# Degrees, column sums and chunk 6's features moved between feed-forward and neighbour sums

## The edit

The degrees are turned in two halves, one ahead of the last turn of the residual and one behind it. The column sums multiply with one column of ones in place of 128, and ScalarE spreads the result over 128 columns as it copies it. Chunk 6's features are made between the two halves of chunk 7's second feed-forward product, and VectorE adds chunk 7's second residual behind its work on chunk 6's features.

```diff
-            nc.scalar.activation(csT[0:HID, :], ps[0:HID, B_OUT, 0:P], ACT.Copy).then_inc(cs_copied, 1)
+            nc.scalar.activation(csT[0:HID, :], ps[0:HID, B_OUT, 0:1].to_broadcast([HID, P]), ACT.Copy).then_inc(cs_copied, 1)
...
-                second_sum(i)
+                if i + 1 < NC:
+                    second_sum(i)
                 if i >= 1:
                     hidden(i - 1)
                     hidden_range(i - 1)
                     row_scores(i - 1)
+            second_sum(NC - 1)
             hidden(NC - 1)
             hidden_range(NC - 1)
             largest()
...
-            def ff2(c):
+            def ff2(c, begin=0, end=SUB):
                 pe.wait_ge(gelu_made, NM * c + NM)
                 if c >= 1:
                     pe.wait_ge(x2_made, c)
-                for s in range(SUB):
+                for s in range(begin, end):
...
-                last.then_inc(ff2_done, 1)
+                if end == SUB:
+                    last.then_inc(ff2_done, 1)
...
-                ff2(i)
                 if i + 1 < NC:
+                    ff2(i)
                     turn_h2(i + 1)
-                if i >= 1:
+                if 1 <= i < NC - 1:
                     hidden(i - 1)
+            ff2(NC - 1, 0, 2)
+            hidden(NC - 2)
+            ff2(NC - 1, 2, SUB)
...
-                    last = nc.tensor.matmul(ps[0:HID, B_OUT, 0:P], hsum[:, s, :], onesf,
+                    last = nc.tensor.matmul(ps[0:HID, B_OUT, 0:1], hsum[:, s, :], onesf[:, 0:1],
                                             start=s == 0, stop=s == SUB - 1)
...
-            def degrees():
+            def degrees(begin, end):
                 pe.wait_ge(counts_in, 16)
                 pe.wait_ge(h2T_made, NC)
-                for s in range(SUB):
+                for s in range(begin, end):
...
-                last.then_inc(deg_done, 1)
+                if end == SUB:
+                    last.then_inc(deg_done, 1)
...
             pe.wait_ge(gelu_made, NM * NC)
             pe.wait_ge(x1_made, NC)
+            degrees(0, 2)
             turn_x2(NC - 1)
+            degrees(2, SUB)
             hidden(NC - 1)
             turn_range()
             spread_top()
             column_sums()
-            degrees()
             sums(0, 0, HALF)
```

## The program it belongs to

```python
# layer 0
h = layer_norm(x, g1, be1); q, k, v = split(h @ w_qkv)
attn = softmax(where(adj != 0, q @ k.T * SCALE, -inf))      # per head
x = x + (attn @ v) @ w_proj + b_proj
x = x + gelu(layer_norm(x, g2, be2) @ w1 + b1) @ w2 + b2
# layer 1
h = x @ Wt.T + bt                                           # features, 64 wide
s = leaky_relu(h @ Wa.T + ba, 0.2)
w = softmax(where(adj > 0, s, -9e15), axis=1)
y = x + (w @ h) @ Wp.T + bp
out = gamma * (y - mean(y)) * rsqrt(var(y) + EPS) + beta
```

## Baseline

| | |
|---|---|
| Time, median of 3 runs | 1210.74 us (1210.43 to 1210.86) |
| Profiled execution, its own time | 1212.64 us |
| Span of that execution | 1210.8 us |
| TensorE busy in the span | 1136.3 us (94%) |
| VectorE, ScalarE, GpSimd busy | 1094.9, 1054.4, 926.9 us |
| Last second residual (L543, VectorE), start and duration | 1123.10, 0.69 us |
| Last turn (L747, TensorE), start | 1124.51 us |
| Last features (L772, TensorE), start and duration | 1125.83, 1.11 us |
| First neighbour sum (L821), start | 1134.02 us |

### Its profile

How to read it: one execution, slowest core, us unless ns; L and a number is a source line. 1 busy time by engine, 2 the same in 40 slices (tenths; PEclk the granted TensorE clock), 3 DMA queues, 4 the chain that set the end, 5 groups by cost and what they waited for, 6 DMA issues and landing times.

```text
span 1210.8 us, 31138 instructions
## 1 busy us (share of the span) xinstructions
PE 1136.3 (94%) x11554; PEld 317.8 (26%) x11554; DVE 1094.9 (90%) x1580; ACT 1054.4 (87%) x1210; POOL 926.9 (77%) x993
## 2 busy tenths in 40 slices
PE   5888899999999999999999999999999999899896
PEld 2222221111211112111211111121121112477554
DVE  6888989999999999999999999999999999675576
ACT  4999999999999999999999999999999999333200
POOL 5677668999999999999998878888888887453111
PEclk8999999999999999999999999999999999899898
DMA  5131123433333333333333333333333332536251
GB/s 158 54 105 53 50 83 111 121 90 88 106 89 89 88 106 89 89 88 106 89 89 88 106 89 89 89 106 90 88 89 106 89 89 70 145 111 272 76 169 38
DMA packets 45599, 119.21 MB, mean 98 GB/s; under 512 B 8609, under 2 KB 22754, under 8 KB 35202
## 3 DMA queue, kind: packets, MB, share of 16 engines
q1 hardware_dynamic: 32130, 98.39, 25.6%
q0 software_dynamic: 9216, 16.78, 7.4%
q10 hardware_dynamic: 4096, 1.97, 0.6%
HBM read 93.92 MB, written 23.20 MB: 97 GB/s over the span
## 4 chain that ended last, share of the span: by engine, by line
ACT 66%; PE 17%; issue 10%; DVE 6%; POOL 1%; DVEq 0%; DMA 0%; POOLq 0%; ACTq 0%
ACT probs L1310 37%; ACT probs L1304 26%; PE ps L821 4%; DVE probs L1429 3%; PE ps L1622 3%; PE ps L764 2%; PE ps L755 2%; PE ps L1539 1%; DVE acc_sb L1439 1%; PE ps L1534 1%; PE ps L872 1%; PE ps L772 1%; PE ps L835 1%; PE ps L728 1%; PE ps L1647 1%
## 5 line engine op out<-in xcount | busy, mean ns | idle before, releaser
L1429 DVE SCALAR_TENSOR_TENSOR probs<-m,ps 128x512 f32<-128x512 bf16 (+1 forms) x1024 | 924.0, 951 | 33.2 <-PE ps L1622 15.4
L1310 ACT ACTIVATE probs<-probs 128x1536 f32<-128x1536 f32 x512 | 839.0, 1639 | 0.9
L1198 POOL TENSOR_TENSOR probs<-probs,m 128x512 f32<-128x512 f32 x512 | 596.6, 1166 | 143.6 <-ACT probs L1304 93.9
L1647 PE MATMUL ps<-probs,v_sb 128*17 128x512 f32 x4096 | 537.0, 597 | 0.0
L1622 PE MATMUL ps<-kq 32*128 32x512 bf16 x6144 | 425.0, 379 | 44.0 <-DVE probs L1429 19.6
L1304 ACT ACTIVATE probs<-ps 128x512 f32<-128x512 f32 x512 | 382.0, 746 | 8.0 <-PE ps L1622 6.9
L1622 PEld LDWEIGHTS ps<-kq 32*128 32x128 bf16 x6144 | 116.1, 92 | 554.7 <-ACT probs L1304 423.1
L1185 POOL TENSOR_SCALAR m<-adj_in 128x512 bf16<-128x512 int32 x256 | 157.2, 614 | 0.0
L1647 PEld LDWEIGHTS ps<-probs,v_sb 128*17 128x17 f32 x4096 | 73.8, 95 | 196.4 <-issue 183.7
L408 POOL TENSOR_TENSOR v_sb<-v_sb,cols 128x4 f32<-128x4 f32 (+1 forms) x9 | 8.7, 969 | 66.1 <-DVE v_sb L682 66.1
L821 PE MATMUL ps<-kq,probs 128*128 128x512 fp8e4 x224 | 52.2, 393 | 0.0
(11 more groups left out here) (147 smaller groups left out, 536.7 us busy)
## 6 DMA issues: line engine op xcount, KB each, us to landing
adj_in<-in_adj_t SPq DMA_DIRECT2D x64, 1024.0 KB, 5.5
mask_t<-m POOLq DMA_DIRECT2D x64, 256.0 KB, 5.8
kq<-mask_t SPq DMA_DIRECT2D x16, 1024.0 KB, 10.7
attn_t<-acc_sb SPq DMA_DIRECT2D x16, 256.0 KB, 6.4
q_shift<-in_x SPq DMA_DIRECT2D x8, 256.0 KB, 6.1
adj_in<-attn_t SPq DMA_DIRECT2D x16, 128.0 KB
adj_in<-inverse_t SPq DMA_DIRECT2D x8, 256.0 KB
adj_in<-in_x SPq DMA_DIRECT2D x8, 256.0 KB
```

The lines of the kernel that those rows point to most:

```text
L1198: nc.gpsimd.tensor_tensor(pr, pr, m01[:, (k // 2) % MRING, :], ALU.mult).then_inc(postmasked, 1)
L1310: nc.scalar.activation(pr, pr, ACT.Exp, scale=UNIT).then_inc(exped, 1)
L1429: nc.vector.scalar_tensor_tensor(out=pr, in0=m.to_broadcast([P, n, CH]), scalar=1.0, in1=ps[:, b:b + n, :], op0=ALU.subtract, op1=ALU.add)\
L1647: last = nc.tensor.matmul(ps[RT * hh:RT * hh + VW, 6 + g, :], v_sb[:, t, h * VW:(h + 1) * VW], probs[:, k % SLOTS, hh // 2, (hh % 2) * CH: ...
```

## Expected

TensorE was taken to bound the changed stretch; 1.84 + 0.6 - 0.2, about 2.2 us, limited to 2.0 by VectorE, was worth 1.0 to 1.3 us saved given the low clock, hence 1209.5 us, range 1205.8 to 1210.9.

## Measured

The kernel needs nearly the same time, 0.2% less.

The changed kernel takes 1209.65 us (median of 19 runs, 1208.4 to 1209.9); the kernel before took 1212.17 us over 19 runs beside it (1210.35 to 1213.23). The ratio is 0.998 (95% interval 0.9973 to 0.9987): 2.5 us faster, between 1.6 and 3.3 us. The profiled execution took 1208.58 us, with a span of 1206.7 us.

What follows compares the result with a forecast made beforehand.

Steps and rivals of the forecast that it cites:

- The degrees left the chain that ends last: TensorE's last chain: the degrees, 1.84 us, leave it and run in TensorE's wait and during ScalarE's copy.
- The start of the neighbour sums: End of TensorE's chain: sums start 1.84 + 0.6 - 0.2, about 2.2 us, earlier; VectorE's low halves bound it to 2.0.
- The column sums saved: TensorE's column sums keep eight weight loads, lose nearly all moving columns: 0.6 us of their 1.90 saved.
- VectorE's first low half: Before the neighbour sums: VectorE's low halves bound their earlier start, so 2.0 us instead of about 2.2.
- The moved features delay the last turn: Chunk 6's features inside the last feed-forward product: the last turn starts about 0.2 us later.
- 2.0 us buys work worth 1.0 us at full clock: Low-clock stretch: removed work ran at 0.50; if the clock rises at the same moment, saved 1.0 to 1.3 us.
- That the clock falls again: TensorE's idle time between the last features and the scale remains, so the clock was expected to fall again.
- The case in which the earlier degrees hold it up: First 16 neighbour sums: clock kept up, also saving 16 x 0.16, 2.6 us; kernel about 1206; three in ten.
- the slower kernel with a low clock some 5 us longer: Neighbour sums: low clock lasts some 5 us longer, costing 2.5 us, giving 1212.2; slower by over 0.2% 0.04.

## Afterwards

### Why the prediction was right in the time and half short in the gain

**The main cause.** The degrees left the chain that ends last, and moving them alone gives as much as the whole change: the kernel took 1209.25 us against 1211.97 (ratio 0.9979), and with the whole change 1209.65 us against 1212.17 (0.998). The column sums with one moving column, alone, gave a ratio of 0.9989 (0.998 to 0.9998; the degrees' interval is 0.997 to 0.9988, so their lead over the column sums is likely, not shown). The two do not add: with both gone, TensorE waits 0.60 us for VectorE. The forecast named the degrees first; it stood at 1209.5 us with a range of 1205.8 to 1210.9.

**The start of the neighbour sums: right, by two misses that cancel.** It was forecast 2.0 us earlier and came 1.92 earlier. The column sums saved 0.89 us (1.90 to 1.01), not 0.6. But then TensorE waits 0.60 us for VectorE's first low half (the low one of the two fp16 halves of the features, which the sums multiply), for which the forecast had taken off 0.2. Before, that half was done at 1131.75 while TensorE was at its column sums and degrees until 1134.09, so nothing waited for it. The moved features delay the last turn by 0.23 us, forecast as 0.2.

**The step that failed: "2.0 us buys work worth 1.0 us at full clock".** It took the clock to rise at the same moment as before, and so the saving as 1.0 to 1.3 us; measured were 2.5 us (1.6 to 3.3). The clock rose earlier. Counted from the start of chunk 7's second feed-forward product, it rose after 20.0 us before and after 16.5 and 17.1 us in two traces of the changed kernel; counted from the first sum, after 5.1 us before and 3.6 and 4.2 us. So in these traces the earlier start was kept whole, and the first 16 sums fell from 6.11 to 5.35 and 5.65 us on top: together 2.68 and 2.40 us, which is the size of the measured gain. With the degrees alone moved, or the column sums alone changed, the rise came 17.2 and 16.5 us after that product's start; with the features alone moved, where the sums started no earlier, 19.8. Over these six traces, in time from the start of the span, a later first sum goes with a later rise each time (1130.71 and 1134.26 at one end, 1134.09 and 1139.22 at the other). But the distance between the two is not fixed (2.6 to 5.1 us), and the low spell lasted 10.2 us in three of the six and 6.8 us in the others. So an unchanged moment of the rise is what failed; what sets that moment, and how much of a single trace's figure is a draw of that run, stays open.

The Trainium skill, "TensorE: Matmul & The Clock Gate", section "What's actually happening", says that the throttled state is the default and activity releases it. The traces agree: the clock comes back 2.6 to 5.1 us into the unbroken sums, and, in the six traces above, earlier in the span where the sums begin earlier. The same section says that how many products run slow varies between runs of one kernel; the 5.35 and 5.65 us of the first 16 sums in two traces of the changed kernel agree.

**That the clock falls again: right.** It fell to 0.50, the 1.2 GHz level, in both traces of the changed kernel. The case in which the earlier degrees hold it up, given three chances in ten and 1206 us, did not come. Nor did the slower kernel with a low clock some 5 us longer: the spell was 6.8 us in both, against 10.2 before. What the clock costs here was measured by filling TensorE's idle time with unused products in the kernel before: in the trace the clock stayed at 1.00 and the first 16 sums took 3.56 us, and the kernel took 1206.97 us against 1212.53 (ratio 0.996, 4.9 us).

**What the removed work was worth.** Degrees and column sums took 1.84 and 1.90 us at the low clock and 1.00 and 1.02 us at the full one. In one trace each of the two kernels with unused products in TensorE's waits, with the clock at 1.00 up to there, the change shortens the way to the first sum by only 0.23 us (12.95 to 12.72), because VectorE's low half ends it. In these traces nearly all of the gain is thus a gain at the low clock. In the time this could not be confirmed: the clock of the changed kernel fell behind that point all the same, and it took 1209.2 us. The moved features, alone, bring nothing: a ratio of 1.0005 (0.9996 to 1.0015); the change without them was not run.

**The time right, the gain half.** The kernel before had stood at 1210.74 us in 3 runs and stands at 1212.17 in 19; the forecast took off 1.2 us from the first, the change took 2.5 from the second. That 1209.5 came within 0.2 us of the measured time is luck: a time before that was 1.4 us too low and a saving 1.3 us too small cancel. Executions differ by as much ahead of every edit: chunk 7's second product starts between 1117.76 and 1119.72 us over the traces.

### What to carry to other kernels

When work is taken out of a stretch at the low clock, don't hold the moment of the clock's rise fixed: here it came earlier where the dense work behind the removed part began earlier, and the saving came out twice as large. Price removed work at both clocks, and ask first why the clock is low: filling most of 2.5 us of idle TensorE time (waits of 1.51 and 0.95 us) with unused products gave 4.9 us, the whole rearrangement 2.5. And look for the wait that the removed work had hidden: here 0.60 us for VectorE's low half.

### What was not expected of the hardware

- Removing work may let the clock fall. With the waits ahead filled, the kernel before, which ran its column sums and degrees while VectorE made the first low half, kept the clock at 1.00 in its one trace; the changed kernel, without the degrees there, waited 0.99 us, and in its one trace the clock fell to 0.50 within that wait, for 3.4 us. That the wait was the reason is not shown.
- The clock can also fall while TensorE works: with the degrees alone moved it fell within the last features, which then took 1.66 us in place of 1.12.
- With the features alone moved, the last turn, reached after 1.02 us of idle TensorE, started 0.28 us after the addition that it waited for; with the degrees just ahead of it, in three traces of the changed kernel, 0.04 us after. Work in a wait went with a shorter start behind it.
- Weight loads slow with the clock too: the degrees' eight, of 32 x 128 fp32, took 1.78 us at 0.50 in the kernel before, and 0.96 us at 1.00 with the waits filled.
